# A recurrent attention and a gated feed-forward block: another order of loads and work, and identity products on TensorE

## The diff under test

The loads are put in another order: x of units 0 to 3 first, then v of units 0 and 1 apart, then the weights. The lists of all engines are written in another order: among others, the three weight checks stand between other steps of ScalarE, the decay is written after three of the first statistics, and TensorE's branch comes after e_T(3) and p_T(2), which stood inside both branches before. Products of the identity with itself (warm) are added to TensorE's list at eight places. The last down products of the last group, from tile 20, are called for one half of the channels at a time, with semaphores of their own.

The old lists, are left out of it.

```diff
+TAIL = 3 * MC + 2
...
+            def load_v(k):
+
+                g = k - GU + 1
+                if k < GU or g < TOK_UNITS // GU:
+                    bs = seqs(k) if k < GU else slice(g * GU * UB, (g + 1) * GU * UB)
+                    sp.dma_start(vt[:, bs, :], v_tok[bs, :, :].rearrange("b t c -> t b c")).then_inc(s_vt[k], 16)
...
-            load_x(0); load_x(1); load_v(0)
+            load_x(0); load_x(1); load_x(2); load_x(3); load_v(0); load_v(1)
             sp.dma_start(wgu[:, :, :, :].rearrange("p c m n -> p (c m n)"), w_gu).then_inc(s_wgu, 16)
             sp.dma_start(wd[:, :, :].rearrange("p m n -> p (m n)"), w_d).then_inc(s_wd, 16)
-            load_x(2); load_x(3); load_res(0); load_v(1)
-            load_x(4); load_x(5); load_v(2); load_res(1)
-            load_x(6); load_x(7); load_v(3); load_res(2); load_res(3)
+            load_res(0); load_v(2); load_x(4); load_x(5); load_v(3); load_res(1)
+            load_x(6); load_x(7); load_v(4); load_res(2); load_res(3)
...
+            bias1(0); weigh(0); bias1(1); bias1(3); weigh(1); divide(0); whi(0); first(0); add_y(0); divide(1)
+            add_y(1); weigh(2); rstd2(0); whi(1); whi(2); rstd2(1); bias1(5); whi(4); weigh(3); whi(3); divide(2)
+            first(1); add_y(2); whi(5); divide(3); rstd2(2); low_h(0); low_h(1); add_y(3); low_h(2); low_h(3)
+            rstd2(3); bias1(7); first(2); divide(4); add_y(4); low_h(4); rstd2(4); divide(5); add_y(5); low_h(6)
+            low_h(7); rstd2(5); low_h(8); low_h(9); first(3); divide(6); add_y(6); low_h(10); rstd2(6); divide(7)
...
-            act.wait_ge(s_lift, 3)
-            nc.scalar.activation(elift[:, :], lift[:, :], ACT.Exp).then_inc(s_f, 1)
+
+            def elift_():
+                act.wait_ge(s_lift, 3)
+                nc.scalar.activation(elift[:, :], lift[:, :], ACT.Exp).then_inc(s_f, 1)
...
+            rstd1(0); elift_(); expk(0); rstd1(1); expk(1); rstd1(3); log_den(0); recip(0); expk(2); wcheck(0)
+            wcheck(1); log_den(1); recip(1); wcheck(2); expk(3); log_den(2); rstd2a(0); rstd1(5); recip(2); rstd2a(1)
+            norm2(0); norm2(1); high_n(0); expk(4); high_n(1); expk(5); log_den(3); recip(3); tables(SILU); silu(0)
+            silu(1); high_h(0); silu(2); norm2(2); high_h(1); silu(3); high_h(2); high_n(2); high_h(3); silu(4)
+            silu(5); tables(LN_EXP); log_den(4); rstd1(7); recip(4); norm2(3); expk(6); high_n(3); high_h(4)
+            high_h(5); log_den(5); expk(7); recip(5); tables(SILU); silu(6); silu(7); norm2(4); high_h(6); silu(8)
+            high_n(4); tables(LN_EXP); log_den(6); high_h(7); recip(6); tables(SILU); silu(9); high_h(8); norm2(5)
+            high_h(9); silu(10); silu(11); high_n(5); high_h(10); tables(LN_EXP); log_den(7); high_h(11); recip(7)
+            tables(SILU); silu(12); silu(13); norm2(6); high_h(12); high_n(6); silu(14); high_h(13); silu(15)
+            high_h(14); silu(16); norm2(7); high_h(15); high_h(16); high_n(7); silu(17); silu(18); high_h(17)
+            high_h(18); silu(19); silu(20); high_h(19); silu(21); high_h(20); high_h(21); silu(22); silu(23)
+            high_h(22); high_h(23)
...
+            def decay_():
+
+                dve.wait_ge(s_zero, 1)
+                dve.wait_ge(s_dcol, 1)
+                for c in range(CC):
+                    cols = decay[:, c * UB:(c + 1) * UB, 1:T]
+                    last = nc.vector.tensor_scalar(cols, cols, dcol[:, c:c + 1], None, ALU.add)
+                last.then_inc(s_decay, 1)
...
+            def finish_c(c):
+
+                dve.wait_ge(s_x1, UNITS)
+                dve.wait_ge(s_tail[c], 1)
+                residual(GROUPS - 1, c)
+
+            lift_(); stats1(0); aggr1(0); stats1(1); stats1(2); decay_(); stats1(3); aggr1(1); aggr1(2); scan_e(0)
+            aggr1(3); denom(0); scan_p(0); scan_e(1); numer(0); denom(1); scan_p(1); scan_e(2); numer(1); denom(2)
+            stats2(0); stats1(4); wany_(); aggr2(0); stats1(5); aggr1(4); aggr1(5); stats2(1); publish(); aggr2(1)
+            scan_p(2); stats1(6); scan_e(3); numer(2); low_n(0); denom(3); low_n(1); scan_p(3); stats1(7); numer(3)
+            stats2(2); gated(0); aggr2(2); scan_e(4); gated(1); mulp(4); gated(2); scan_p(4); gated(3); low_n(2)
+            denom(4); aggr1(6); stats2(3); aggr1(7); aggr2(3); numer(4); scan_e(5); mulp(5); gated(4); gated(5)
+            denom(5); low_n(3); scan_p(5); stats2(4); low_rest(5); aggr2(4); numer(5); scan_e(6); gated(6); mulp(6)
+            gated(7); finish(0); denom(6); low_n(4); gated(8); stats2(5); aggr2(5); scan_p(6); numer(6); gated(9)
+            mulp(7); scan_e(7); gated(10); low_n(5); denom(7); gated(11); scan_p(7); stats2(6); aggr2(6); low_rest(11)
+            numer(7); gated(12); gated(13); finish(1); low_n(6); gated(14); stats2(7); aggr2(7); gated(15); gated(16)
+            low_n(7); gated(17); gated(18); low_rest(17); gated(19); finish(2); gated(20); gated(21); gated(22)
+            gated(23); low_rest(23); finish_c(0); finish_c(1)
...
             def e_T(u):
                 pe.wait_ge(s_ek, u + 1)
-                if u == 0:
-                    pe.wait_ge(s_ident, 1)
-                else:
+                if u >= 1:
                     pe.wait_ge(s_den, u)
...
-            def down_(n, exact):
+            def down_(n, exact, chunks):
...
-                for c in range(CC):
+                for c in chunks:
                     for i, a in enumerate(acts):
                         cs = slice(c * P, (c + 1) * P)
                         last = nc.tensor.matmul(ps_d[:, c, :], wd_r[:, m, cs] if exact else wd[:, m, cs],
                                                 a if exact else a.bitcast(F32),
                                                 start=m == 0 and i == 0, stop=m == MC - 1 and i == len(acts) - 1)
-                    last.then_inc(s_dn, 1)
+                    if n < TAIL:
+                        last.then_inc(s_dn, 1)
+                    elif n == GROUPS * MC - 1:
+                        last.then_inc(s_tail[c], 1)
+
+            def warm(k):
+
+                for _ in range(k):
+                    nc.tensor.matmul(ps_f[:, RING - 1, 0:P], ident[:, :], ident[:, :], start=True, stop=True)
...
                 def down(n):
-                    down_(n, exact)
...
+                    down_(n, exact, range(CC) if n < TAIL else (0,))
+
+                def downb(n):
+                    down_(n, exact, (1,))
+
+                n_T(0); n_T(1); warm(3); p_T(3); warm(2); e_T(4); gate(0); up(0); x1_T(2); gate(1); up(1); gate(2)
+                up(2); gate(3); up(3); n_T(2); gate(4); gate(5); x1_T(3); down(0); e_T(5); down(1); up(4); down(2)
+                n_T(3); down(3); e_T(6); x1_T(4); gate(6); gate(7); down(4); up(6); down(5); up(7); gate(8); n_T(4)
+                up(8); up(9); down(6); x1_T(5); gate(9); gate(10); down(7); e_T(7); up(10); gate(11); n_T(5); down(8)
+                down(9); gate(12); up(12); x1_T(6); gate(13); down(10); down(11); up(13); up(14); n_T(6); gate(14)
+                gate(15); x1_T(7); up(15); gate(16); down(12); up(16); down(13); n_T(7); gate(17); down(14); gate(18)
+                down(15); up(18); down(16); gate(19); up(19); down(17); gate(20); gate(21); up(20); up(21); down(18)
+                gate(22); up(22); gate(23); down(19); down(20); downb(20); down(21); downb(21); down(22); downb(22)
+                down(23); downb(23)
+
+            pe.wait_ge(s_ident, 1)
+            warm(12); e_T(0); warm(3); p_T(0); warm(4); e_T(1); warm(9); p_T(1); e_T(2); warm(8); x1_T(0); warm(9)
+            x1_T(1); e_T(3); count(); p_T(2)
             pe.wait_ge(s_wgu, 16)
             pe.wait_ge(s_wd, 16)
             pe.wait_ge(s_flag, 1)
```

More of the change, by code:

```diff
@@ L129, in build @@
         s_xt = [sem(f"s_xt{u}") for u in range(UNITS)]
-        s_vt = [sem(f"s_vt{g}") for g in range(GROUPS)]
+        s_vt = [sem(f"s_vt{k}") for k in range(GU + GROUPS - 1)]
         s_xc = [sem(f"s_xc{g}") for g in range(GROUPS)]
@@ L150, in build @@
             "s_gate", "s_up", "s_sil", "s_h", "s_hh", "s_hl", "s_hx", "s_dn", "s_fin"))
+        s_tail = [sem(f"s_tail{c}") for c in range(CC)]
         def seqs(u):
@@ L158, in pair, with v_load @@
             return (seqs(u), u + 1) if u < GU else (slice((u - 1) * UB, (u + 1) * UB), u // GU + GU)
+        def v_load(u):
+            return u if u < GU else u // GU + GU - 1
         def unit_cols(u):
@@ L200, in load_x @@
                 sp.dma_start(xt[:, seqs(u), :], x_tok[seqs(u), :, :].rearrange("b t c -> t b c")).then_inc(s_xt[u], 16)
[L202 to L205, removed]
+            def load_v(k):
[3 more added lines that the diff above has]
+                    sp.dma_start(vt[:, bs, :], v_tok[bs, :, :].rearrange("b t c -> t b c")).then_inc(s_vt[k], 16)
                 else:
                     o = (g - TOK_UNITS // GU) * GT
-                    sp.dma_start(vc[:, :, o:o + GT], v_ch[:, o:o + GT].rearrange("(k p) n -> p k n", p=P)).then_inc(s_vt[g], 16)
```

(36 more changed lines are left out.)

## The program it belongs to

```python
k = layernorm(x)                     # over 256 channels
w, u = -exp(time_decay), time_first  # per channel
# per sequence, step t: aa, bb decay by exp(w) and take up exp(k)*v and exp(k)
y[t] = (aa + exp(u + k[t]) * v[t]) / (bb + exp(u + k[t]))
aa, bb = exp(w) * aa + exp(k[t]) * v[t], exp(w) * bb + exp(k[t])
x1 = x + y
n = layernorm(x1)
g, p = (n @ gate_w.T) * gate_s, (n @ up_w.T) * up_s
out = x1 + ((silu(g) * p) @ down_w.T) * down_s
```

## Where the time went without the edit

| what | before |
|---|---|
| time, median of 3 | 110.24 us |
| profiled execution: time / span | 110.51 us / 108.7 us |
| busy PE, DVE, ACT, POOL | 85.4, 83.3, 78.6, 67.7 us |
| products of 512 columns: gate and up / down (the last inner tile included) | 176 / 88 |
| busy PE in 10 to 20 us, in 60 to 70 us | 3.64 us, 10.00 us |
| busy DVE in 0 to 10, 10 to 20, 60 to 70, 90 to 100 us | 4.55, 9.85, 9.65, 5.07 us |
| granted TensorE clock, mean | 0.987 |

### Profiler output for the unedited kernel

The page is one execution under the profiler, slowest core; times in us unless marked ns, Lnnn a source line. Parts: engine busy times, 40 slices in busy tenths (PEclk is TensorE's granted clock), DMA queues, the critical chain, the costliest instruction groups (busy, mean ns, idle before and its releaser), DMA issues.

```text
span 108.7 us, 1445 instructions
## 1 busy us (share of the span) xinstructions
PE 85.4 (79%) x382; PEld 65.8 (61%) x382; DVE 83.3 (77%) x170; ACT 78.6 (72%) x136; POOL 67.7 (62%) x96
## 2 busy tenths in 40 slices
PE   0016431767799999989997999999899999999930
PEld 0013310555587888848685888778687877887710
DVE  1836999999978699899999999999984547522460
ACT  4274999569994778999999879999949723564400
POOL 2025978998533969784798497783979520674400
PEclk9999999999999999999999999999999999999995
DMA  2999999993000000000000050000050000500005
GB/s 47 321 388 416 372 348 379 364 386 127 0 3 0 9 0 0 0 0 0 0 0 0 0 199 0 3 0 0 0 193 0 0 0 19 183 0 0 0 25 180
DMA packets 6458, 10.77 MB, mean 99 GB/s; under 512 B 560, under 2 KB 3632, under 8 KB 6320
## 3 DMA queue, kind: packets, MB, share of 16 engines
q1 hardware_dynamic: 6304, 10.62, 27.3%
q10 hardware_dynamic: 144, 0.03, 0.2%
HBM read 8.55 MB, written 2.10 MB: 98 GB/s over the span
## 4 chain that ended last, share of the span: by engine, by line
PE 59%; DVE 16%; ACT 9%; POOL 5%; issue 4%; DMA 2%; DVEq 1%; POOLq 0%; ACTq 0%
PE ps_f L650 36%; PE ps_d L665 13%; PE ps_a L605 3%; DVE sbe L492 3%; ACT L320 2%; POOL yk L265 2%; PE ps_x L624 2%; PE ps_x L632 2%; DMA vec<-vecs 2%; DVE sbp L503 2%; POOL xc L271 2%; DVE st L467 2%; DVE den L517 2%; DVE h L564 1%; DVE num L527 1%
## 5 line engine op out<-in xcount | busy, mean ns | idle before, releaser
L650 PE MATMUL ps_f<-xh,wgu_r 128*128 128x512 f32 x88 | 36.4, 413 | 0.1
L650 PE MATMUL ps_f<-xl,wgu_r 128*128 128x512 f32 x88 | 35.3, 401 | 0.0
L306 POOL TENSOR_TENSOR hl<-h,hh 128x512 fp32r<-128x512 f32 x20 | 26.1, 1318 | 10.5 <-ACT hh L420 10.5
L564 DVE SCALAR_TENSOR_TENSOR h<-ps_f,vec,sil 128x512 f32<-128x512 f32 (+1 forms) x24 | 18.0, 748 | 12.0 <-PE ps_f L650 7.5
L409 ACT ACTIVATE sil<-ps_f,vec 128x512 f32<-128x512 f32 x20 | 13.7, 688 | 10.8 <-PE ps_f L650 10.7
L650 PEld LDWEIGHTS ps_f<-xh,wgu_r 128*128 128x128 f32 x88 | 17.1, 194 | 4.5 <-ACT sil L409 0.6
L650 PEld LDWEIGHTS ps_f<-xl,wgu_r 128*128 128x128 f32 x88 | 17.0, 193 | 3.7
L605 PE MATMUL ps_a<-ident,ek 128*128 128x128 f32 x32 | 7.3, 372 | 12.0 <-ACT ek L349 9.9
L665 PE MATMUL ps_d<-hh,wd_r 128*128 128x512 f32 x40 | 16.5, 412 | 0.0
L665 PE MATMUL ps_d<-hl,wd_r 128*128 128x512 f32 x40 | 15.8, 395 | 0.0
L420 ACT ACTIVATE hh<-h 128x512 fp32r<-128x512 f32 x20 | 12.2, 627 | 1.7 <-DVE h L564 1.6
(11 more groups left out here) (71 smaller groups left out, 130.6 us busy)
## 6 DMA issues: line engine op xcount, KB each, us to landing
xt<-x_tok SPq DMA_DIRECT2D x8, 256.0 KB, 9.2
xc<-x_ch SPq DMA_DIRECT2D x4, 512.0 KB, 10.1
out_ch<-xc SPq DMA_DIRECT2D x8, 256.0 KB, 2.6
wgu<-w_gu SPq DMA_DIRECT2D x1, 1408.0 KB, 8.3
vt<-v_tok SPq DMA_DIRECT2D x2, 512.0 KB, 8.3
vc<-v_ch SPq DMA_DIRECT2D x2, 512.0 KB, 9.1
wd<-w_d SPq DMA_DIRECT2D x1, 768.0 KB, 9.7
vec<-vecs ACTq DMA_DIRECT2D x1, 25.0 KB, 2.4
```

The costliest lines, as they stand in the source:

```text
L306: nc.gpsimd.tensor_tensor(hl[:, m, :], h[:, n % HS, :], hh[:, m, :].bitcast(F32), ALU.subtract).then_inc(s_hl, 1)
L564: nc.vector.scalar_tensor_tensor(h[r, n % HS, :], ps_f[r, slot(n, 1) % RING, :], vec[r, V_US + m:V_US + m + 1], sil[r, n % 2, :], ALU.mult ...
L650: last = nc.tensor.matmul(ps_f[:, i % RING, :], w, a, start=c == 0 and x is xh, stop=c == CC - 1 and x is xl)
```

## A guess before measuring

VectorE was taken to bind until the first feed-forward product, a nearly full TensorE after it; savings of 2.3 + 1.0 + 0.7 + 0.1 - 0.2 = 3.9 us went with a forecast of 106.3 us, range 104.0 to 109.2.

## Measured

Run time went down by 4.3%.

| | before | after |
|---|---|---|
| time, median | 110.36 us (4 runs) | 105.54 us (105.1 to 106.11, 4 runs) |
| ratio | 1 | 0.9573 (95%: 0.9517 to 0.9629) |
| span of the profiled execution | 108.7 us | 103.6 us |
| first gate begins (chain) | 32.10 us | 29.02 us |
| from there to the end of the last down product | 72.05 us | 70.13 us |

A forecast was written before the change was run, and what follows sets the result against it.

The forecast's parts named there:

- The first gate: Start of the feed-forward part: its first product was to begin 2.3 us sooner, near 29.8 us.
- the first transposes: TensorE before the first scan: four were to take 0.44 instead of 1.12 us if identity products keep TensorE fast.
- The statistics of units 2 and 3: VectorE's lead: with x loaded first, they fit the 2.66 us pause before the first scan, saving 1.5 to 1.7 us.
- The checks of the weights: Ahead of the first reciprocal: no longer there, so the first division comes some 3 us earlier, taking second x1 off the path.
- The fast start of the products: First 24 feed-forward products: beginning warm, they take 5.66 us at the later rate instead of 6.63, saving 1.0 us.
- The holes later on: From the first gate to the last down product: about 2 of some 72 us are holes, 0.7 to go.
- The tail: Last products: their order changes little, as the chain of silu, product and halves stays after the last gate; 0.1 us.
- The cost of the added products: Identity products on TensorE: they lie in pauses and cost 0.1 to 0.3 us.
- The way to the other side: Before the first gate: late weights and their GpSimd copies hold it to 33 us, giving 111.3 us; slower had chance 0.09.

## Review

### Why the prediction was right, and where its sum was not

The forecast was 106.3 us, from 104.0 to 109.2; measured were 105.54 us against 110.36.

The main cause of the outcome is that TensorE's first feed-forward product, the first gate, began 3.08 us sooner (29.02 instead of 32.10 us). In front of it VectorE's first scan began 0.84 us sooner, and VectorE needed 20.08 instead of 21.89 us from there to the low half of the second unit's normalised input, which the gate needs. Two things had to come together for that. The statistics of x of units 2 and 3 are taken ahead of the first scan: with them back between the scans, that stretch of VectorE took 23.95 us and the whole kernel 109.55. And identity products in TensorE's pauses keep its transposes short, mostly 0.66 us for four instead of 1.1: with them left out the stretch took 21.63 us and the kernel 108.1 (ratio 0.9815, 0.9708 to 0.9921). Such products in the pauses of the old order alone gave 108.65 us (0.9867, 0.9784 to 0.995). Of the 5.1 us of span, 3.08 are the first gate, about 1.0 are real products that began at full speed, and about 0.9 came later on with the new order. These shares, and all starts below, are read from one profiled execution of each kernel.

- **The first gate.** Forecast 2.3 us sooner, measured 3.08: right in kind, 0.8 too small. The mis-sized term is the effect of the identity products ahead of the gate. I had counted only the first transposes, 0.68 us, from 1.12 us for four to the 0.44 that four take among other products; they took 0.76. With the identity products left out of the new order, the first gate came 1.73 us later (30.75 us): 0.35 ahead of the first scan and 1.55 in VectorE's stretch behind it, less 0.17 after that, as each group of four transposes between the scans took 1.1 us and VectorE had to wait for them.
- **The statistics of units 2 and 3, 1.5 to 1.7 us for filling VectorE's pause.** The pause was filled (the wait of 2.66 us is gone), and VectorE's stretch became 1.81 us shorter. But a step of the reasoning failed, hidden by a sum that came out: the term isn't a worth of its own. Without the identity products the same move left the stretch only 0.26 us shorter than before. And with only these statistics, and the root and bias that hang on them, back at their old places, the kernel took 109.55 us (0.9906, 0.9866 to 0.9946) and the first gate began 3.30 us later, since ScalarE then waited 3.88 us for them in front of the first reciprocal and the third unit's exp.
- **The checks of the weights.** I called the early division, some 3 us earlier, a way to take the second x1 off the path and gave it no time of its own. It came 3.83 us earlier (13.41 instead of 17.24 us). What held it before were three locks on one door: on ScalarE the checks until 15.25 us, then the root for the norm of units 2 and 3, at 15.95 us, behind their statistics; and on GpSimd the weight copies until 16.45 us with the bias of units 2 and 3 behind them until 17.04. With all of them out of the way the first reciprocal ran at 11.67 instead of 16.39 us. With the three checks put back in one block the kernel took 111.49 us (1.0115, 1.0006 to 1.0224), but this price isn't that of the checks alone: in the new lists the root of units 2 and 3 stood behind them, and behind the root GpSimd's bias, its weighing of unit 1 (18.05 instead of 11.68 us) and the first division. No run put the old place of the weight copies back. By the ratios the two undone parts cost 3.7 and 6.0 us, together far more than the whole gain, so the gain can't be written as a sum over these parts, as I had written it.
- **The fast start of the products.** Forecast 1.0 us. The first 24 took 6.63 us before; after, 24 in a row take 5.61. Leaving the identity products out lengthened the part behind the first gate by 1.31 us, adding them to the old order shortened it by 1.06. This term was right.
- **The holes later on**, TensorE's idle time behind the first gate. Forecast 0.7 us, measured 1.92 minus 1.0, thus 0.9: with identity products in both, the part behind the first gate is 70.99 us in the old order and 70.13 in the new (70.09 to 70.32 in three other kernels with the new order there). The size was right. The forecast put about 2 us of holes behind the first gate; the trace has fourteen groups of transposes there and not the fifteen counted, so it is 0.4 more. Which of the many moves closed them was not tried, so no step of the forecast is shown here.
- **The tail.** Forecast 0.1 us; from the last product to the end it is 4.45 after 4.55 us, as forecast.
- **The cost of the added products.** Forecast 0.1 to 0.3 us, as they lie in pauses. Five of the fifty stand in the last 1.73 us of the chain ahead of the first gate. But the transposes of p among them, at 27.46 us, also needed GpSimd's weighing, which ended at 26.53, so the first three of the five held them up by 0.93 us at most. Without these five the gate began at 29.18 us, no sooner, and the kernel took 105.6 us, ratio 0.9532 (0.9466 to 0.9597) against 0.9573 with them: no net cost that could be measured, but also no net gain.
- **The way to the other side**, weights that come too late for the first gate, did not occur: the last copy of gate and up weights ran at 26.46 us and took 0.77, and the gate began at 29.02. But the load order did push the weights' landing by over a microsecond (to 12.26 us from 11.1), and with the checks in one block that became the head of the chain.

### What to carry to other kernels

When several steps that end at about the same time all stand ahead of another, moving one alone may bring nothing. Here all moves but that of the statistics gave a ratio of 0.9906, no better than the 0.9867 of the identity products alone. Follow the lists of all engines from the waiting step back, and move all that hold it. Price work that is moved off an engine not by its own duration but by what stands behind it in the other engines' lists. Where TensorE has pauses in a latency-bound lead, small products in them can pay twice, in the transposes of the lead and in the first real products. In the lead they brought 0.75 us where checks and copies still held it, and 1.73 where these were gone.

### What the runs showed of the hardware

The clock column doesn't show the slow start: in the kernel before it reads 1.00 for 10 to 34 us, yet four transposes took 1.06 to 1.12 us until 31 us, and the first products began 0.43 us apart before they went to 0.23. In the kernel without the last five identity products the same 0.43 us stood at a granted clock of 0.50, so both are the lower of the two levels (1.2 and 2.4 GHz). This agrees with the Trainium skill, "TensorE: Matmul & The Clock Gate", Part 1, by which the clock starts at its lower level and activity releases it.

A pause of 1.7 us was followed by the lower level in some executions and not in others. In the kernel after, TensorE waited 1.70 us in front of the first transposes of the normalised input, and the clock fell (windows of the kernel after):

```profile
20.00:24.00 4.00, 1.90 (x18) 1.46 (x18) 3.96 (x17) 3.52 (x12) 3.83 (x9) 1.00 1.07 375
24.00:26.00 2.00, 1.78 (x9) 1.39 (x10) 2.00 (x5) 2.00 (x6) 1.85 (x4) 0.60 0.74 272
26.00:28.00 2.00, 2.00 (x12) 2.00 (x12) 2.00 (x5) 2.00 (x6) 2.00 (x3) 0.55 0.07 26
28.00:30.00 2.00, 2.00 (x15) 1.80 (x14) 1.97 (x4) 1.95 (x3) 1.86 (x3) 1.00 0.00 0
```

In the kernel with the statistics alone put back, the same transposes followed a pause of 1.71 us and stayed fast (TensorE's timeline of that kernel):

```profile
28.04 0.66 PE L653 MATMUL ps_x<-ident,nt 128*128 128x128 f32 x4 [1.71 <-ACT nt L387]
29.02 0.66 PE L653 MATMUL ps_d<-ident,nt 128*128 128x128 f32 x4 [0.33 <-ACT nt L387]
```

The same transposes followed a wait of 1.70 us in three more kernels. Without the last five identity products the clock fell (0.70 in 24 to 26 us, then 0.50), with x and statistics of units 2 and 3 as before it fell too (0.78 in 28 to 30 us, then 0.50), and with the checks in one block it stayed at 1.00. What TensorE did just before doesn't sort them: its busy time in the four microseconds up to the transposes was 1.90 us in the kernel after (20 to 24 us), whose clock fell, and 1.90 us with the statistics alone put back (24 to 28 us), whose clock stayed. Why it fell in three and not in two is not settled. The Trainium skill, "TensorE: Matmul & The Clock Gate", Part 1, calls the moment at which the clock rises variable from run to run; whether that holds for the fall too, no run here shows.
